# Splitting the serial stretches of a soft-slot mixture, with its row statistics taken a stage earlier, in a four-stage transformer kernel

**Profile.** One profiled execution on the slowest core, in us unless ns is written; L12 is line 12 of the kernel. 1 busy time (PEld: TensorE's weight loads), 2 busy tenths in 40 slices (PEclk: granted clock), 3 DMA queues, 4 the chain that ended last, 5 costly groups with the idle time before them and its releaser, 6 DMA issues. The chain is left out here.

```text
span 4470.5 us, 71143 instructions
## 1 busy us (share of the span) xinstructions
PE 3979.3 (89%) x24296; PEld 2398.9 (54%) x24408; DVE 3145.9 (70%) x4707; ACT 2259.9 (51%) x3512; POOL 1978.9 (44%) x1469
## 2 busy tenths in 40 slices
PE   4888888867996799999999999999994999789999
PEld 1544444546995333333333333333333888679998
DVE  4666666653222577777777777777767999789998
ACT  1554555566663455555555555555552333245554
POOL 1000000026402755555555555555413999744444
PEclk9999999989997799999999999999997999899999
DMA  3222222142322000000000000000002000000000
GB/s 75 31 32 33 32 32 32 31 147 71 109 76 65 8 6 6 5 6 5 5 5 5 5 6 6 6 5 5 1 1 66 0 0 0 10 16 8 8 8 9
DMA packets 87457, 108.77 MB, mean 24 GB/s; under 512 B 14529, under 2 KB 59585, under 8 KB 86593
## 3 DMA queue, kind: packets, MB, share of 16 engines
q1 hardware_dynamic: 78994, 88.34, 8.5%
q0 software_dynamic: 8192, 16.79, 1.3%
HBM read 41.13 MB, written 37.75 MB: 18 GB/s over the span
## 5 line engine op out<-in xcount | busy, mean ns | idle before, releaser
L1718 ACT ACTIVATE c_probs<-c_ps_scores,c_shift,c_key_scale 128x512 f32<-128x512 f32 x1024 | 740.1, 773 | 662.1 <-PE c_ps_scores L1774 662.1
L1551 POOL TENSOR_TENSOR c_square<-c_raw 128x512 f32<-128x512 f32 x256 | 287.6, 1123 | 802.0 <-ACT c_raw L1731 801.8
L449 DVE TENSOR_REDUCE a_neg_max<-a_ps_max 128x1 f32<-128x384 f32 (+3 forms) x704 | 428.3, 637 | 264.4 <-PE a_ps_max L580 260.3
L1774 PE MATMUL c_ps_scores<-c_queries,c_keys 64*128 64x512 f32 x2048 | 579.6, 643 | 15.4 <-issue 15.4
L1788 PE MATMUL c_ps_out<-c_probs,c_v 128*64 128x512 f32 x2048 | 555.8, 621 | 1.2 <-DVE c_outT L1681 1.1
L1558 POOL TENSOR_TENSOR c_inverse<-c_norm,c_power 128x8 f32<-128x8 f32 x256 | 554.3, 2165 | 0.6 <-DVE c_norm L1641 0.6
L1675 DVE RECIPROCAL c_rsum<-c_ps_sum 128x512 f32<-128x512 f32 x128 | 429.7, 3357 | 140.3 <-PE c_ps_sum L1798 139.8
L1774 PEld LDWEIGHTS c_ps_scores<-c_queries,c_keys 64*128 64x128 f32 x2048 | 154.3, 185 | 374.6 <-ACT c_probs L1718 206.3
L511 ACT ACTIVATE a_probs<-a_ps_st 128x768 f32<-128x768 f32 x256 | 207.3, 810 | 284.7 <-PE a_ps_st L593 284.7
L578 PE MATMUL a_ps_max<-a_heads_k,a_heads_q 128*128 128x128 bf16 (+3 forms) x992 | 271.1, 311 | 68.7 <-DVE a_neg_max L449 36.2
L2315 POOL TENSOR_TENSOR d_weights<-d_expd,d_total 128x2048 f32<-128x2048 f32 x64 | 231.8, 3622 | 178.4 <-DVE d_total L2351 178.4
(11 more groups left out here) (278 smaller groups left out, 8604.8 us busy)
## 6 DMA issues: line engine op xcount, KB each, us to landing
a_heads_q<-a_parts_q SPq DMA_DIRECT2D x192, 64.0 KB
a_heads_k<-a_parts_k SPq DMA_DIRECT2D x192, 64.0 KB
b_sorted_rows<-b_nothing SPq DMA_DIRECT2D x46, 256.0 KB, 3.1
b_w_in<-b_sorted_rows SPq DMA_DIRECT2D x46, 256.0 KB, 2.8
routed_given<-b_w_in SPq DMA_DIRECT2D x46, 256.0 KB, 2.0
out_dram<-x_rows SPq DMA_DIRECT2D x64, 64.0 KB, 1.5
b_w_in<-in_w_W SPq DMA_DIRECT2D x1, 2048.0 KB, 10.4
b_w<-in_w_W SPq DMA_DIRECT2D x8, 256.0 KB
```

Source lines behind the costliest of these rows:

```text
L449: nc.vector.tensor_reduce(neg_max[:, qt, h:h + k], ps_max[:, u % 2, 0:k * cols].rearrange("p (h c) -> p h c", c=cols), AX.X, ALU.max, nega ...
L1551: nc.gpsimd.tensor_tensor(square[i % 2][:, :], raw[i % RAWS][:, :], raw[i % RAWS][:, :], ALU.mult).then_inc(square_ready, 1)
L1718: nc.scalar.activation(probs[pair % 2][:, kt, odd, :], ps_scores[:, 2 * half + odd, :], ACT.Exp, bias=shift[:, h:h + 1], scale=key_scale[p ...
L1774: last = mm(ps_scores[:, 2 * half + odd, :], keys[par][own, pair, kt * P:(kt + 1) * P], queries[par][own, pair, :], start=True, stop=True)
```

**Starting point.**

| what | before |
|---|---|
| median of 3 runs | 4474.54 us |
| the profiled execution, its span | 4472.4 us, 4470.5 us |
| PE busy | 3979.3 us (89%) |
| DVE, ACT, POOL busy | 3145.9 (70%), 2259.9 (51%), 1978.9 us (44%) |
| PE / DVE / POOL busy in the 60 us from 1960 us (cosine attention in full flow) | 57.89 / 48.06 / 35.56 us |
| PE busy in the 40 us from 3520 us (slots, pass 1) | 39.75 us |
| PE busy in the 60 us from 3380 us (slots, before pass 1), granted clock | 17.97 us, 0.56 |

**Reference program.**

```python
x = x + causal_attention(layernorm(x))            # 16 heads of 8, ALiBi
x = x + top2_of_8_experts(layernorm(x))
# cosine attention: 16 heads of 64, 512 keys
q, k, v = split(layernorm(x) @ w_qkv)
qn, kn = q / norm(q), k / norm(k)
attn = softmax(qn @ kn.T * exp(min(logit_scale, log 100)))
x = x + (attn @ v) @ w_out + b_out
# soft slots: 64 experts of 32 slots each, over all 8192 rows
h = layernorm(x)
logits = h @ phi_w.T + phi_b                      # 8192 x (64, 32)
D = softmax(logits, over the 32 slots);  C = softmax(logits, over the 64 experts)
s = tanh(layernorm(clip(D.T @ h)))                # 2048 slots x 128
y = s @ expert_w[n] + expert_b[n]
x = x + C @ y
```

**Modification.** Five things are done. (1) Cosine attention's weights are split into parts at the start of VectorE's program, not after the first normalisation. (2) In the pieces made while no batch attends, ScalarE takes the squares straight from PSUM and GpSimd doesn't. (3) The mean and 1/deviation of the final rows are taken inside cosine attention, one batch at a time, as soon as a batch is finished, and kept in the routing buffers. (4) At the head of the slots stage the rows are normalised with these, twelve batches by VectorE and four by ScalarE, and phi is taken apart on VectorE; the bias row of phi is loaded over its row as soon as the weights have landed, since the subtraction now leaves that row alone. (5) Between the passes the slots go in halves and banks: the second scaling is folded into ScalarE's tanh, turning, expert matmuls, bias and store are done bank by bank, and the wait for the slots read back stands ahead of their first use and no longer ahead of pass 2.

```diff
+class FinalRows:
+    def __init__(self, routed):
+        self.mv = routed.gates[:, :].rearrange("p (i two) -> p i two", two=2)
+        self.rstd = routed.places[:, :].bitcast(F32).rearrange("p (b k) -> p b k", b=BATCHES)[:, :, 0:TILES]
...
+                def take_final_rstd(b):
+                    pool.wait_ge(final_mv_ready, b + 1)
+                    nc.gpsimd.tensor_tensor(ln.var[:, :], ln.mv[:, :, 1], ln.eps[:, :], ALU.add).then_inc(final_var_ready, 1)
+                    nc.gpsimd.tensor_copy(final.mv[:, bass.ds(TILES * b, TILES), :], ln.mv[:, :, :])
+                    pool.wait_ge(final_var_ready, b + 1)
+                    nc.gpsimd.tensor_tensor(final.rstd[:, bass.ds(b, 1), :].rearrange("p o t -> p (o t)"), ln.var[:, :], ln.power[:, :],
+                                            ALU.pow)\
+                        .then_inc(final_rstd_ready, 1)
                 def step(after, b, bb, old, par):
                     for s in range(STEPS):
+                        if old is not None and s == FINAL_STEP + 1:
+                            take_final_rstd(old)
...
+                        if made and bb is not None:
...
+                    if b is None and bb is None and old is None:
+                        prepare_weights()
...
+                        if s == FINAL_STEP and old is not None:
+                            take_final_statistics(old)
...
-                            if b is None:
-                                prepare_weights()
...
+                def take_final_statistics(b):
+                    if isinstance(b, int):
+                        dve.wait_ge(final_rstd_ready, b)
+                    dve.wait_ge(y_added, b + 1)
+                    nc.vector.tensor_copy(ln.carrier[:, :], gates_now[:, 0:1])
+                    for t in range(TILES):
+                        last = nc.vector.bn_stats(ln.stats[:, t, :], rows_of(b)(t))
+                    last.then_inc(final_stats_ready, 1)
+                    dve.wait_ge(final_stats_ready, b + 1)
+                    nc.vector.tensor_copy(ln.carrier[:, :], ln.stats[:, 0, 0:1])
+                    for t in range(TILES):
+                        last = nc.vector.bn_aggr(ln.mv[:, t, :], ln.stats[:, t, :])
+                    last.then_inc(final_mv_ready, 1)
...
+                            if bb is None:
+                                above_zero(act, norm2_ready, seen - 1)
+                                nc.scalar.activation(square[i % 2][:, :], ps_front[:, :], ACT.Square).then_inc(square_ready, 1)
...
-            LN_GROUPS = 4
-            GROUP_BATCHES = BATCHES // LN_GROUPS
-            ln = LayerNorm(mem, "d_ln", GROUP_BATCHES * TILES)
...
-                    sp.wait_ge(phi_taken, 1)
+                    sp.wait_ge(w_loaded, 16 * len(loads))
                     sp.dma_start(phiT_in[0:1, :], w["phi_b"]).then_inc(bias_loaded, 16)
...
+                    for bank in range(BANKS):
+                        tiles = slice(bank * BANK_TILES, (bank + 1) * BANK_TILES)
+                        sp.wait_ge(slot_out_ready, bank + 1)
+                        sp.dma_start(slots_dram.rearrange("j s k d -> (j s) k d")[:, tiles, :], slot_out[:, tiles, :])\
+                            .then_inc(slots_stored, 16)
...
-                    ln.set_up(nc, pool)
-                    ln.take_rstd(nc, pool, 0)
-
                     pool.wait_ge(w_loaded, 16 * len(loads))
-                    nc.gpsimd.tensor_tensor(phiT_in[:, :], phiT_in[:, :], phi_first[:, :], ALU.subtract).then_inc(phi_taken, 1)
-                    ln.take_rstd(nc, pool, 1)
-                    pool.wait_ge(phiT_high_ready, 1)
-                    nc.gpsimd.tensor_tensor(phiT[1][:, :], phiT_in[:, :], phiT[0][:, :], ALU.subtract).then_inc(phiT_ready, 1)
-                    for g in range(2, LN_GROUPS):
-                        ln.take_rstd(nc, pool, g)
+                    nc.gpsimd.memset(phi_first[0:1, :], 0.0).then_inc(first_zeroed, 1)
...
-                    for g in range(LN_GROUPS):
-                        first = ln.tiles * g
-                        ln.run(nc, dve, lambda t: X[:, first + t, :], xn_all[:, first:first + ln.tiles, :], g)
-
+                    nc.vector.tensor_copy(row_rstd[:, :].rearrange("p (b t) -> p b t", t=TILES), final.rstd).then_inc(row_rstd_ready, 1)
+                    dve.wait_ge(row_rstd_ready, 1)
+                    nc.vector.scalar_tensor_tensor(less_mean[:, :], final.mv[:, :, 0], -1.0, row_rstd[:, :], ALU.mult, ALU.mult)\
+                        .then_inc(less_mean_ready, 1)
+                    def normalise(b):
+                        for i in range(TILES * b, TILES * (b + 1)):
+                            last = nc.vector.tensor_scalar(xn_all[:, i, :], X[:, i, :], final.mv[:, i, 0:1], row_rstd[:, i:i + 1],
+                                                           ALU.subtract, ALU.mult)
+                        last.then_inc(normed_dve, 1)
+                    own = [b for b in range(BATCHES) if b not in ACT_BATCHES]
+                    for b in own[0:6]:
+                        normalise(b)
+                    dve.wait_ge(bias_loaded, 16)
+                    dve.wait_ge(first_zeroed, 1)
+                    nc.vector.tensor_tensor(phiT_in[:, :], phiT_in[:, :], phi_first[:, :], ALU.subtract).then_inc(phi_taken, 1)
+                    for b in own[6:8]:
+                        normalise(b)
+                    dve.wait_ge(phiT_high_ready, 1)
+                    nc.vector.tensor_tensor(phiT[1][:, :], phiT_in[:, :], phiT[0][:, :], ALU.subtract).then_inc(phiT_ready, 1)
+                    for b in own[8:]:
+                        normalise(b)
                     dve.wait_ge(phiT_ready, 1)
...
                     dve.wait_ge(slots_made, 1)
-                    nc.vector.tensor_scalar(slots[:, :, :], ps_slots[:, :, :], SLOT_LOW, SLOT_HIGH, ALU.max, ALU.min).then_inc(clipped, 1)
-                    dve.wait_ge(clipped, 1)
-                    for s in range(SLOT_TILES):
-                        last = nc.vector.bn_stats(stats[:, s, :], slots[:, s, :])
-                    last.then_inc(slot_stats, 1)
-                    dve.wait_ge(slot_stats, 1)
-                    for s in range(SLOT_TILES):
-                        last = nc.vector.bn_aggr(mv[:, s, :], stats[:, s, :])
-                    last.then_inc(slot_mv, 1)
-                    dve.wait_ge(slot_rstd, 1)
-                    for s in range(SLOT_TILES):
-                        last = nc.vector.tensor_scalar(slots[:, s, :], slots[:, s, :], mv[:, s, 0:1], rstd[:, s:s + 1],
-                                                       ALU.subtract, ALU.mult)
-                    last.then_inc(slot_normed, 1)
-                    dve.wait_ge(experts_loaded, 16 * (TILE_EXPERTS + 1))
                     for bank in range(BANKS):
                         tiles = slice(bank * BANK_TILES, (bank + 1) * BANK_TILES)
+                        nc.vector.tensor_scalar(slots[:, tiles, :], ps_slots[:, tiles, :], SLOT_LOW, SLOT_HIGH, ALU.max, ALU.min)\
+                            .then_inc(clipped, 1)
+                    for half in range(2):
+                        tiles = range(half * SLOT_TILES // 2, (half + 1) * SLOT_TILES // 2)
+                        dve.wait_ge(clipped, 2 * (half + 1))
+                        for s in tiles:
+                            last = nc.vector.bn_stats(stats[:, s, :], slots[:, s, :])
+                        last.then_inc(slot_stats, 1)
+                        dve.wait_ge(slot_stats, half + 1)
+                        for s in tiles:
+                            last = nc.vector.bn_aggr(mv[:, s, :], stats[:, s, :])
+                        last.then_inc(slot_mv, 1)
+                    for half in range(2):
+                        tiles = slice(half * SLOT_TILES // 2, (half + 1) * SLOT_TILES // 2)
+                        dve.wait_ge(slot_rstd, half + 1)
+                        nc.vector.scalar_tensor_tensor(slot_shift[:, tiles], mv[:, tiles, 0], -1.0, rstd[:, tiles], ALU.mult, ALU.mult)\
+                            .then_inc(slot_less_mean, 1)
+                    dve.wait_ge(experts_loaded, 16 * (TILE_EXPERTS + 1))
+                    def turn_to_sbuf(bank):
+                        cols = slice(bank * BANK, (bank + 1) * BANK)
+                        dve.wait_ge(slotsT_made, bank + 1)
+                        nc.vector.tensor_copy(slotsT[:, cols], ps_logits[:, cols]).then_inc(slotsT_ready, 1)
+                    def add_bias(bank):
+                        tiles = slice(bank * BANK_TILES, (bank + 1) * BANK_TILES)
                         dve.wait_ge(experts_made, bank + 1)
-                        last = nc.vector.tensor_tensor(slot_out[:, tiles, :], ps_slots[:, tiles, :], expert_b[:, tiles, :], ALU.add)
-                    last.then_inc(slot_out_ready, 1)
+                        nc.vector.tensor_tensor(slot_out[:, tiles, :], ps_slots[:, tiles, :], expert_b[:, tiles, :], ALU.add)\
+                            .then_inc(slot_out_ready, 1)
```

(110 more changed lines are left out.)

**After the run.** Run time went down by 1.6%.

The changed kernel takes 4401.4 us (median of four runs, 4400.2 to 4404.58); the kernel before took 4474.59 us beside it. The ratio is 0.9837, with a 95% interval of 0.982 to 0.9854, so some 73 us are gone.

| stretch, us | before | after | difference |
|---|---|---|---|
| program start to cosine attention (code unchanged) | 1401.9 | 1404.6 | +2.7 |
| to its first piece (weights, gathers, first normalisation) | 29.9 | 28.0 | -1.9 |
| first piece to first exponential | 74.9 | 57.5 | -17.4 |
| first exponential to last addition (full flow) | 1867.2 | 1866.1 | -1.0 |
| last addition to start of the slots stage | 1.7 | 5.9 | +4.2 |

The account below looks back on a forecast made before the run. The prediction took TensorE to bound the kernel in full flow, with the change acting mostly where it idles. Its terms, 4474.5 - 33 - 21.5 - 11 + 5, gave 4414 us; it forecast 4416 us, range 4400 to 4434 us.

Parts of the forecast that it names:

- two large terms: Gains forecast ahead of pass 1, 33 us, and from the clip to pass 2's logits, 21.5 us.
- two smaller ones: At cosine attention: a gain of 11 us as it starts, and 5 us lost over 14 batches in full flow.
- The head of the slots stage: Before pass 1, 61.9 us from first statistics to first logits: statistics and power waits go, about 26 us left; gain 33 us.
- its price for the new head: Before pass 1, VectorE's 48 tiles at 0.26 us each, taken from 4.19 us for 16, make 12.6 us.
- Between the passes: Clip to pass 2's logits, 40.3 us: read-back wait 10 us, way to the last bias 27.7 to about 16; gain 21.5 us.
- Cosine attention's start: Early weight splitting gains about 3 us; GpSimd's steps without the square shrink from 4.1 to about 3.2 us; gain 11 us.
- the count of steps: As cosine attention starts, GpSimd's steps shrink from 4.1 to about 3.2 us for eight steps.
- a little: As cosine attention starts, the small further gain expected after the eight shortened GpSimd steps; no size of its own given.
- The cost in full flow: In each of 14 batches VectorE and GpSimd get 1.6 us more; 0.4 us a batch exposed, 5 us lost.
- The way to a slower kernel: GpSimd's wait for VectorE's statistics holds back squares, 14 times 5.5 us, about 4488 us; chance of slower 0.02.
- the 2 us that were put on top of the sum: Whole kernel: the terms summed to 4414 us, but 4416 us was given as the forecast figure.

**Why the prediction was right, and where a term was off.**

The forecast was 4416 us (its terms add up to 4414), with 4400 to 4434 us as its range; 4401.4 us came, 1.4 us inside its low end. Its direction and its two large terms held, and two smaller ones, both at cosine attention, did not.

**The head of the slots stage (33 us forecast, 32.9 measured) is the main cause of the gain,** 33 of 73 us. Before, 61.9 us lay between the start of this stage and its first logits; after, it was 24.8 us, with 4.2 us more ahead of it for the last batch's statistics. With the old head and the old statistics put back in the changed kernel, these two stretches together grew by 32.9 us in the trace and the whole run by 28.0 us. What went are waits and repeated work: VectorE took statistics for 16 tiles, sat idle 3.3 to 3.4 us for GpSimd's power, normalised, four times over. The forecast named these. It didn't name a third part, though its price for the new head, 0.26 us a tile, takes it out. In two of the four rounds 16 tiles took 8.36 and 8.35 us in place of 4.19, because the first tile alone took 4.51 us: it began 0.07 us after one of GpSimd's subtractions of phi, which took 4.50 us, and ended 0.08 us after it. The other 15 tiles ran at 0.26 us each. So an estimate from these rows puts 8.3 of the 33 us on these two holds (2 x 4.17); no kernel here puts phi alone back on GpSimd. The Trainium skill, page "GPSIMD Engine Reference", section "Specifications", says that GpSimd's interfaces to SBUF are shared with VectorE and that they contend when VectorE's instruction is in a 2-port mode or has two inputs in SBUF. The trace agrees that VectorE lost time beside GpSimd, 4.2 us in each of these rounds; which mode the instruction was in, it doesn't show. With phi moved to VectorE all 48 tiles ran at 0.26 to 0.27 us. Inside the forecast's sum for the new head (its terms add up to 25 us, it wrote 26, and 24.8 came) two sizes were off and cancelled: phi's subtractions took 2 x 2.29 us where 6.4 us had been put, and from the last tile to the logits it took 4.9 us where 3 us had been put.

**Between the passes (21.5 us forecast, 19.7 measured).** The stretch went from 40.3 to 20.6 us. The wait for the read-back that no longer stands ahead of pass 2 is worth 7.4 us of it: put back alone, the stretch took 28.0 us. The other 12 us are the halves and banks. The forecast counted 10 us for the wait, and from the last bias to the logits 10.3 us went (12.6 to 2.3); 3 of them come from storing bank by bank, after which the read-back is issued 2.4 us behind the last bias and not 5.4. It made the way to the last bias 16 us, and it was 18.3, in place of 27.7. It gave no terms for the 16, so which one was off stays open. In the trace the 18.3 us are VectorE's and GpSimd's until tanh starts (7.0 us), tanh until TensorE turns the second bank (3.2 us), TensorE without a gap (7.3 us) and the last bias (0.8 us). The cut-up tanh is a cost that the forecast didn't mention, but only its first half or so stands in this chain. Sixteen instructions of 128 x 128 took 6.26 us, 0.39 us each, where one of 128 x 2048 had taken 1.91 us. The Trainium skill, page "ScalarE: Activation LUTs", section "Rules for kernel authors", budgets about 0.3 us for each instruction and 0.83 ns for each element; an estimate by it is 0.41 us for the small one and 2.0 us for the large. Both traces agree, with 0.39 and 1.91 us.

**Cosine attention's start (11 us forecast, 19.3 measured in the profiled execution) was undersized.** The forecast gave 3 us to splitting the weights early and 8 us to the squares. The weights gave 1.9 us: the forecast had the loads land 9 us after the stage begins, and VectorE could start after 10.7 us, since its one semaphore also covers an 8 KB load issued last. With the squares put back on GpSimd alone the kernel took 4416.96 us, 15.6 us more. The mechanism was the one forecast: GpSimd's gather, square and power set the pace of these steps, and without the square its gathers follow each other at 3.1 us in place of 4.1, where 3.2 had been forecast. With a multiplication of the same size, on data nobody needs, given back to GpSimd the kernel took 4411.52 us, so up to two thirds of the effect is the engine's own time. (Up to the eleventh piece GpSimd had no gap in that kernel, and some 8 us are plainly its own; behind it, the multiplication also held up VectorE, and the two aren't told apart.) The step that failed is the count of steps: the forecast stopped at the eight with a gather, which is 8 us of the gain. From the first to the eleventh piece the time went from 37.8 to 27.7 us, but from there to the first exponential, where GpSimd had a square and a power a piece and no gather, it went from 37.1 to 29.8 us too, and there the forecast had put "a little". Part of that last number is luck: three other kernels with the same instructions in this stretch took 34.0 us there, not 29.8, and 61.3 to 61.4 us in all, not 57.5; see the last section. So some 14 us of the 17.4 are to be expected again.

**The cost in full flow (5 us forecast) is not there.** The forecast took VectorE's 1.6 us a batch and let a quarter through, because VectorE was busy 48 of 60 us. The full flow took 1866.1 us with the statistics (1864.4 to 1865.8 us in three other kernels that have them), 1867.2 us before the change, and 1866.1 us with them taken out of the changed kernel. Three times the statistics added 3.3 us where 29 us of work were added. The averaged share was the wrong reading: at the place where the statistics stand VectorE was about to wait 1.12 us for a square, then for an inverse, and then for TensorE's sums, and the next reciprocal starts 9.48 us after the addition with or without them. The way to a slower kernel that the forecast named, GpSimd's wait for these statistics holding back its squares by 5.5 us a batch, didn't occur: the full flow would have been 77 us longer.

The two misses are 8 and 6 us, both towards a faster kernel. With the 2 us that were put on top of the sum they account for about the distance from 4416 to 4401 us; the miss between the passes (-1.8 us) and the differences that follow about cancel. Pass 2 was 2.4 us shorter and the unchanged start 2.7 us longer in the profiled execution; no run here tells why.

**What to carry to other kernels.**

Ask of work to be moved not how busy its new engine is but what that engine waits for right after the place where it is put; statistics that, with the waits for their powers, took 31 us of a serial stretch (four times 7.8) cost 4.2 us at its end and nothing measurable inside a pipeline bound by another engine. In a stretch that starts up, list the bounding engine's own instructions in every step, not only in the dearest ones: taking one of 1.05 us from each of 18 steps was worth 15.6 us. A small instruction has a price of its own (tanh in 16 pieces took 6.26 us in place of 1.91), so splitting one to overlap it must buy more than it adds. And before work is given to GpSimd beside a busy VectorE, look at single instructions and not at the mean of a group: the mean of 0.52 us a tile hid one tile of 4.51 us.

**What the runs showed of the hardware.**

An instruction of VectorE can be held for the whole of one of GpSimd's. In the kernel before, a tile of 128 x 128 that otherwise takes 0.26 us took 4.51 us when it began 0.07 us after a GpSimd subtraction of 4.50 us, twice in the same way. In the kernel where GpSimd did a multiplication that nobody needed, a scaling of 128 x 8 numbers on VectorE took up to 1.51 us in place of 0.17, until that multiplication had ended.

The same code takes different times. The stretch up to cosine attention, which no kernel here alters, took 1398.8 to 1404.6 us in the seven profiled executions, and the 18 pieces at cosine attention's start, the same instructions in four of them, took 57.5 us (the changed kernel), 61.3, 61.4 and 61.3 us. The windows of one of the slower ones, the kernel with the wait put back ahead of pass 2:

```profile
1426.50:1453.74 27.24, 19.87 (x62) 12.98 (x62) 11.85 (x28) 15.21 (x28) 23.51 (x19) 0.63 0.06 17
1453.74:1487.76 34.02, 24.39 (x74) 14.90 (x74) 15.88 (x50) 15.81 (x30) 19.33 (x15) 0.65 0.02 5
```

The first parts are alike (27.24 and 27.71 us at a mean granted clock of 0.63 and 0.64), the second differ by 4.2 us, with 0.65 here and 0.83 in the changed kernel, on a scale where 0.5 is 1.2 GHz and 1.0 is 2.4 GHz. TensorE's busy time for the same matmuls differs by 4.6 us (24.39 and 19.79 us). In a stretch of short bursts with waits between them TensorE is granted now one level and now the other, and a difference of a few microseconds between two single traces there can come with the clock and not with the change. That is also why terms of 3 to 5 us are read here from their own stretch and not from the medians of whole runs, which spread over 4 to 9 us.
